# Four graph layers with picked neighbours: packing moved into second picks, GAT row factors in PSUM, graph loops written out

**Trace summary.** How to read it: one execution, slowest core, us unless ns; L and a number is a source line. 1 busy time by engine, 2 the same in 40 slices (tenths; PEclk the granted TensorE clock), 3 DMA queues, 4 the chain that set the end, 5 groups by cost and what they waited for, 6 DMA issues and landing times.

```text
span 2015.1 us, 30115 instructions
## 1 busy us (share of the span) xinstructions
PE 1717.1 (85%) x9380; PEld 1298.9 (64%) x9380; DVE 1440.8 (71%) x3526; ACT 1097.3 (54%) x1405; POOL 1517.1 (75%) x2191
## 2 busy tenths in 40 slices
PE   4776988968889888899889898897889998896877
PEld 2554775757657576577656687575765776575755
DVE  6875887658866788677876788677886688745631
ACT  6665556546555764556555565457645565542152
POOL 6888888888888887888888787888878888881000
PEclk9998999979999899999999989998999999996899
DMA  7232224232242323334233422423333432311010
GB/s 188 72 80 71 74 72 126 75 98 71 72 127 74 103 74 95 100 91 108 73 106 79 112 72 72 124 76 97 78 94 97 106 74 62 103 42 37 1 63 11
DMA packets 154182, 168.95 MB, mean 84 GB/s; under 512 B 103133, under 2 KB 120426, under 8 KB 154026
## 3 DMA queue, kind: packets, MB, share of 16 engines
q1 hardware_dynamic: 119594, 96.43, 17.6%
q0 software_dynamic: 34432, 70.59, 13.3%
HBM read 142.29 MB, written 4.19 MB: 73 GB/s over the span
## 4 chain that ended last, share of the span: by engine, by line
PE 49%; DVE 16%; issue 10%; ACT 9%; POOL 7%; DVEq 4%; DMA 2%; another core or an unknown queue 1%; SPq 0%; ACTq 0%; POOLq 0%
PE spare L901 8%; PE big L1003 8%; POOL gathered L567 6%; PE big L1081 5%; PE side L1113 4%; PE big L1097 4%; PE side L901 3%; DVE pooled L1313 3%; ACT hot L636 3%; PE big L927 3%; DVEq L73 2%; POOL pause L572 2%; ACT hot L639 2%; PE big L994 2%
## 5 line engine op out<-in xcount | busy, mean ns | idle before, releaser
L567 POOL DMA_INDIRECT gathered<-in_x_dram,rows x1076 | 1143.0, 1062 | 258.7 <-issue 176.2
L572 POOL MEMSET pause<- 32x256 bf16 x1076 | 369.3, 343 | 42.0
L901 PE MATMUL spare<-hot,x_part 128*128 128x512 f32 x1328 | 345.7, 415 | 41.7 <-DVE hot L1361 32.4
L901 PEld LDWEIGHTS spare<-hot,x_part 128*128 128x128 f32 x1328 | 257.6, 198 | 106.2 <-issue 45.5
L636 ACT ACTIVATE hot<-running,minus_count 128x2048 fp32r<-128x2048 bf16 (+1 forms) x131 | 250.8, 1914 | 82.1 <-PE spare L901 54.8
L639 ACT ACTIVATE hot<-hot,plus_one 128x2048 fp32r<-128x2048 f32 (+1 forms) x131 | 251.3, 1919 | 4.3
L1313 DVE TENSOR_REDUCE pooled<-gathered 128x128 f32<-128x2176 f32 (+2 forms) x56 | 217.8, 3889 | 24.1 <-DMA gathered<-in_x_dram,rows 21.5
L1003 PEld LDWEIGHTS big<-values,probs_t 128*128 128x128 f32 x1792 | 217.9, 198 | 8.8
L1003 PE MATMUL big<-values,probs_t 128*128 128x129 f32 x1792 | 220.8, 282 | 0.0
L901 PE MATMUL side<-hot,x_part 128*128 128x512 f32 x560 | 153.4, 424 | 57.9 <-ACT hot L639 39.4
L1361 DVE TENSOR_SCALAR hot<-running 128x2048 fp32r<-128x2048 bf16 (+1 forms) x131 | 169.6, 1317 | 32.3 <-PE spare L901 19.0
(11 more groups left out here) (201 smaller groups left out, 2579.1 us busy)
## 6 DMA issues: line engine op xcount, KB each, us to landing
adj_in<-in_adj_dram SPq DMA_DIRECT2D x128, 512.0 KB
gathered<-in_x_dram,rows POOLq DMA_INDIRECT x1076
xs<-in_x_dram SPq DMA_DIRECT2D x8, 512.0 KB
out_dram<-xs SPq DMA_DIRECT2D x8, 512.0 KB
adj_t<-adj_bf SPq DMA_TRANSPOSE x64
packed_t<-group_bits SPq DMA_TRANSPOSE x28
w_sb<-in_L_gnn_W_dram SPq DMA_DIRECT2D x1, 128.0 KB
w_sb<-in_L_gnn_W_dram SPq DMA_DIRECT2D x2, 64.0 KB
```

The costliest lines, as they stand in the source:

```text
L567: (late_gathered if late else rows_gathered[t % RING]).raised_by(pool.indirect_dma_start(out=gathered[:, t % RING, k * C:(k + 1) * C], out ...
L572: last = nc.gpsimd.memset(pause[quarter:quarter + 32, k // (4 * PAUSED), :], 0.0)
L901: last = nc.tensor.matmul(pick_bank(b, q), x_parts[part][:, m, :], hot[:, place_of(b, q, m), :], start=(m == 0 and part == 0), stop=(m == ...
```

**Timings so far.**

| | before |
|---|---|
| median of 3 runs (lowest, highest) | 2012.87 us (2008.79, 2013.88) |
| the profiled execution, its span | 2016.88 us, 2015.1 us |
| mean granted TensorE clock | 0.938 |
| busy: PE, PEld, DVE, ACT, POOL | 85%, 64%, 71%, 54%, 75% |
| chain that ended last: PE, DVE, issue, ACT, POOL | 49%, 16%, 10%, 9%, 7% |
| the two instruction queues | 1.31 + 0.62 MB for 30115 instructions |
| the four matmuls of the attention's queries, graphs 2 and 6 | in the windows at 790 and 1720 us |

**Reference program.**

```python
# layer 0: maximum over the first 25 neighbours (adj is 1024x1024, density 1/64)
scores = jnp.where(A != 0, -arange(N), -inf); vals, idx = top_k(scores, 25)
agg = where(valid, X[idx], -inf).max(axis=2)       # at least 0 where degree <= 25
out = relu(concat([X, agg]) @ W + b)
# layers 1 and 2: GAT
z = h @ W (+ b);  e = leaky_relu(s1[:, :, None] + s2[:, None, :], 0.2)
out = elu(softmax(where(adj > 0, e, NEG)) @ z)
# layer 3: attention and two graph steps
att = softmax((x @ att_W) @ x.T / sqrt(128) + where(adj == 1, 0, -1000))
for W, b in ((W0, b0), (W1, b1)): x = tanh(att @ (x @ W + b))
# each layer: x = layernorm(x + layer(x))
```

**Patch.** Three things at once. (1) `feed` on TensorE, the packing, moves from the head of its place into the middle of picks 1, 5 and 8, between their two chunks; on ScalarE the hot matrix of pick 1 is made ahead of the copy of the packed words. (2) The GAT row factors are written to both banks of `side` in PSUM instead of SBUF. For this the copy of the value sum goes ahead of the row factors, pick 6 goes to `spare`, its maximum is taken between the products 2 and 3, and counting begins after product 2 and does two tiles in each of the last two. (3) Every engine's loop over graphs is written out. Besides, at the head of attention ScalarE copies the projected values before it converts two tiles of the mask, and TensorE waits for the mask only after the scores' matmuls; the maximum of pick 9 is taken one tile earlier.

```diff
-BESIDE = (1, 5, 6, 8, 14)
+BESIDE = (1, 5, 8, 14)
...
-        row_gain = sb("row_gain", [P, N])
-        queries = row_gain
+        queries = sb("queries", [P, N])
...
+        gains = side[:, :]
...
# every engine (GpSimd: Fori(1, B))
-            with sp.Fori(0, LOOPED // 2) as two:
-                graph(two * 2, 0, True)
-                graph(two * 2 + 1, 1, True)
-            for b in range(LOOPED, B):
+            for b in range(B):
                 graph(b, b % 2, False)
...
# ScalarE, gat
-                row_gain_ready.raised_by(nc.scalar.activation(row_gain[:, :], low, ACT.Exp, scale=1.0 - NEG_SLOPE,
+                act.wait_ge(sum_psum.sem, sum_psum.at(b, layer))
+                sum_ready.raised_by(nc.scalar.copy(value_sum[:, 0:C], side[0:1, 512:512 + C]))
+                act.wait_ge(sum_ready.sem, sum_ready.at(b, layer))
+                row_gain_ready.raised_by(nc.scalar.activation(gains, low, ACT.Exp, scale=1.0 - NEG_SLOPE,
                                                               bias=row_shift[:, 0:1]))
                 value_gain_ready.raised_by(nc.scalar.activation(
                     values[:, :, C:C + 1].rearrange("p t a -> p (t a)"), col_gap[:, :], ACT.Exp))
-                act.wait_ge(sum_psum.sem, sum_psum.at(b, layer))
-                sum_ready.raised_by(nc.scalar.copy(value_sum[:, 0:C], side[0:1, 512:512 + C]))
...
# ScalarE, graph
                 feed(b, slot, 0, in_loop)
                 if exists(b, 1, B, in_loop):
                     make_hot(b + 1, 0)
+                    make_hot(b + 1, 1)
                 take_fed(b, 0, in_loop)
-                if exists(b, 1, B, in_loop):
-                    make_hot(b + 1, 1)
...
+                take_xw(b, 0, low_t)
                 for t in range(2):
                     narrow(b, t, place)
-                take_xw(b, 0, low_t)
...
# TensorE
+            def pick_around_feed(b, slot, q, layer, in_loop):
+                half = T // CHUNKS
+                pick_tiles(b + 1, q, range(half))
+                feed(b, slot, layer, in_loop)
+                pick_tiles(b + 1, q, range(half, T))
...
                     else:
-                        pe.wait_ge(sum_ready.sem, sum_ready.at(b, layer))
+                        spare_maxed(b + 1, 4)
                         pick(b + 1, 6)
...
+                        if layer == 2 and j >= T - 2 and t == HALF - 1 and exists(b, 1, B, in_loop):
+                            count(b + 1, 1 - slot, 1, 2 * j - T)
...
-                    if layer == 2 and exists(b, 1, B, in_loop):
-                        if j == 0:
-                            spare_maxed(b + 1, 4)
-                        count(b + 1, 1 - slot, 1, j)
+                    if layer == 2 and j >= 2 and exists(b, 1, B, in_loop):
+                        if j == 2:
+                            spare_maxed(b + 1, 6)
+                        count(b + 1, 1 - slot, 1, j - 2 if j < T - 2 else 2 * j - T + 1)
                 if layer == 1:
                     if exists(b, 1, B, in_loop):
-                        feed(b, slot, layer, in_loop)
                         spare_maxed(b + 1, 3)
                         pick(b + 1, 4)
-                        pick(b + 1, 5)
+                        pick_around_feed(b, slot, 5, layer, in_loop)
                 elif exists(b, 1, B, in_loop):
                     spare_counted(b + 1, 1)
-                    feed(b, slot, layer, in_loop)
                     pick(b + 1, 7)
                     spare_maxed(b + 1, 6)
-                    pick(b + 1, 8)
+                    pick_around_feed(b, slot, 8, layer, in_loop)
...
                 if exists(b, 1, B, in_loop):
-                    feed(b, slot, 0, in_loop)
                     pick(b + 1, 0)
                 pe.wait_ge(iso_ready.sem, iso_ready.at(b, 1))
                 if exists(b, 1, B, in_loop):
-                    pick(b + 1, 1)
+                    pick_around_feed(b, slot, 1, 0, in_loop)
...
-                        pe.wait_ge(adj_narrowed.sem, adj_narrowed.at(b, t + 1))
                         for half in halves:
                             nc.tensor.matmul((low, high)[t % 2][:, half], queries[:, t * P:(t + 1) * P],
                                              xt[:, half], start=True, stop=False, skip_group_check=True)
+                        pe.wait_ge(adj_narrowed.sem, adj_narrowed.at(b, t + 1))
...
# VectorE
                     gat_probs.raised_by(nc.vector.scalar_tensor_tensor(
-                        out=probs_t[:, j, :], in0=row_gain[:, :], scalar=col_gain[:, j:j + 1],
+                        out=probs_t[:, j, :], in0=gains, scalar=col_gain[:, j:j + 1],
                         in1=adj_t[slot][:, j, :], op0=ALU.max, op1=ALU.mult))
-                if picks:
-                    max_pick(b + 1, 2 if layer == 1 else 6)
+                    if picks and layer == 2 and j == 2:
+                        max_pick(b + 1, 6)
+                if picks and layer == 1:
+                    max_pick(b + 1, 2)
...
-                    if t == 5 and picks:
+                    if t == 4 and picks:
                         max_pick(b + 1, 9)
```

More of the change, by code:

```diff
@@ L172, in build_graph_layers @@
     GP = P // GROUP
-    LOOPED = B - 2
     TOP = tops(1)
-    assert C == P and T == 2 * HALF and LOOPED % 2 == 0
+    assert C == P and T == 2 * HALF
     x_rows = x.rearrange("b n c -> (b n) c")
@@ L266, in build_graph_layers @@
         b1_rep = work[:, 1, 0:P]
-        group_key_i = row_gain[:, 0:G].bitcast(I32)
+        group_key_i = queries[:, 0:G].bitcast(I32)
         values = sb("values", [P, T, C + 1])
@@ L576, in _ @@
                 gather(0, t)
-            with pool.Fori(1, B) as b:
+            for b in range(1, B):
                 for t in range(T):
```

**Effect.** Run time went down by 2.7%.

| | before | after |
|---|---|---|
| median (lowest, highest) | 2011.4 us (2008.79, 2013.88), 4 runs | 1955.82 us (1953.47, 1959.06), 4 runs |
| ratio, 95% interval | | 0.9725 (0.9703 to 0.9747) |
| span of the profiled execution | 2015.1 us | 1957.3 us |
| mean granted TensorE clock | 0.938 | 0.946 |
| from one graph's attention queries to the next's | 244, 231, 237, 233, 235, 229, 206 us | 229, 225, 224, 225, 227, 224, 200 us |

The kernel became faster by 55.6 us. The last row already holds all of it. The stretch of gathers is 1800.3 us long before and 1744.9 us after, 55.4 us less.

A forecast was written before the change was run, and what follows sets the result against it. The prediction took TensorE, busy 85% of the span, to set the pace, with GpSimd close behind at about 220 of 232 us a graph. Gains of 65 us, about half lost to new waits, net about 35 us: 1978 us, range 1945 to 2006.

The forecast's parts named there:

- Faster, 1978 us, between 1945 and 2006.: Whole kernel: predicted 1978 us, range 1945 to 2006 us, net gain about 35 us; chance of faster 0.84.
- GpSimd needs about 220 us a graph of 232: GpSimd's 140 gathers a graph, each 1.062 us plus 0.343 us pause and 0.164 us idle, need about 220 us.
- only some 12 us a graph can be won: GpSimd's slack in a graph of 232 us: about 12 us can be won before GpSimd becomes the limit.
- The gains in PSUM leave VectorE's products as long as they are.: GAT row factors in PSUM: VectorE's eight products a layer stay as long as they are; no gain counted.
- The packing fills TensorE's holes, 30 of 39.4 us.: Second chunk of picks 1, 5 and 8: packing runs in TensorE's 39.4 us of waits; 30 us counted.
- Pick 6 no longer waits for the value sum, 6 us: Pick 6, in another bank, no longer waits 7.6 us for the copy of the value sum; 6 us counted.
- the scores start earlier, 10 us: Head of attention: scores no longer wait for the first mask conversion; 10 of 10.9 us waited there counted.
- Later counting, 14 us.: Second attention layer: counting two tiles later gives ScalarE time, about 2 us in 7 graphs, 14 us.
- Loops, 5 us.: Written-out loops over graphs: straight code fetches no more instructions; 5 us counted for boundaries.
- New waits take about half of it back.: New waits on GpSimd's 220 us, later packed words and pick 6's maximum take about half of 65 us.
- the 65 us: Sum of the predicted gains from packing, pick 6, scores, counting and loops, before new waits are taken off.
- Slower, if packed words and late counting delay the key search.: VectorE's key search and gathers delayed, GpSimd loses 3 us in each of 7 graphs: 2030 us; slower's chance 0.08.

**Why the prediction was right in its direction and too small in its size.**

The main cause: two streams of nearly the same length bound the kernel, GpSimd's gathers on one side and the work of TensorE with the engines that feed it on the other, and the change shortened both. Neither half does it alone. The whole change except for the row factors in PSUM gave 0.9937 (0.9913 to 0.9961), the row factors in PSUM alone (with the moves they need) 0.9932 (0.9910 to 0.9955), and all together 0.9725 (0.9703 to 0.9747). Taken away from the changed kernel, the PSUM factors cost 43 us, the filled holes (the new places of the packing and the order at the head of attention) 29 us and the written-out loops 12 us (some 7, 10 and 7 us either way by the intervals), 84 us together where the gain is 55.6 us: a part is worth more beside the others, as the PSUM factors show with 43 us there and 14 us alone.

Why that is so can be estimated from the traces. GpSimd's side is its own time, which leaves out its waits for VectorE within its stretch of gathers, and what lies outside the stretch: 1761 + 215 = 1976 us before, 1720 + 212 = 1932 us after. TensorE's side is the span with the pause after each gather halved, where VectorE waits for no gather after the first graph: 1978 us before, 1904 us after. With the factors back in SBUF GpSimd's side is 1779 + 210 = 1989 us, and the span was 1991 us. With the factors in PSUM alone, GpSimd's side is 1730 + 214 = 1944 us and TensorE's at most some 1978 us, and the span was 1986 us. So each half left one side nearly as long as it had been.

Step by step:

- "Faster, 1978 us, between 1945 and 2006." It was faster, 1955.82 us, inside the range. The gain forecast was 35 us and the measured one 55.6 us. That the two are this near is in part luck: two errors, below, went opposite ways.
- "GpSimd needs about 220 us a graph of 232, so only some 12 us a graph can be won." Naming GpSimd as the second limit was right: with the pause after each gather halved, 128 columns for 256, the kernel before gained 1.6% and the changed one another 2.3%. The 220 us are the step that failed, twice. They were too low: without its waits for VectorE GpSimd needed 227 us a graph in the mean of the seven behind the first. The sum left out the idle time ahead of the pauses (42.0 us) and the gathers' waits for a pause (30.5 us), some 9 us a graph. And they were taken as fixed: the mean of a gather, 1.062 us, was read as its cost, but most gathers take 0.95 us, and the rest of the mean was time in which VectorE held them up. After the change GpSimd needs 221 us a graph, and with the factors put back in SBUF 229 us.
- "The gains in PSUM leave VectorE's products as long as they are." True (1281 and 1276 ns), and the wrong question. The part of the change that the sum gave nothing was the largest. Before, 55 gathers beside a product of two SBUF operands took about 1.78 us for 0.95, 45.9 us longer together; in the changed kernel none was held up beside a product. With the factors put back in SBUF and nothing else, 60 gathers were held up again, for 51.9 us, and the kernel took 1993.51 us, 2.2% more by the ratios.
- The same seen with the Trainium skill: its page "SBUF — State Buffer", section "Who interferes with whom", says that a VectorE instruction with two SBUF inputs contends with a GpSimd instruction that reads SBUF, and not with one that only writes it. The trace agrees on both sides, by that rule: the gathers, whose row lists lie in SBUF, were held up, while of 66 pause memsets that met such a product none was. The same section says that one with a single SBUF input outside the two-port modes doesn't contend; of 97 gathers beside the products with one operand in PSUM none was held up.
- "The packing fills TensorE's holes, 30 of 39.4 us." The wait for the second chunk fell from 39.4 to 10.1 us, 29.3 us. Right. The packing's own waits are gone as well (10.4 us of idle time ahead of it before, none after).
- "Pick 6 no longer waits for the value sum, 6 us; the scores start earlier, 10 us." The first wait, 7.6 us, is gone. The idle time ahead of the scores' matmuls fell from 15.8 to 6.5 us, 9.3 us. Both right.
- "Later counting, 14 us." Over-sized. It was read from a piece of 3.69 us on the chain whose cause the profile doesn't name. TensorE's idle time ahead of that line was 4.9 us in the whole kernel, which is all that could be had; in the changed kernel the matmul that took its place has no idle time ahead of it.
- "Loops, 5 us." Putting them back cost 12 us (0.6%, and the two intervals allow 0.3 to 1.0%), and two other kernels that differ in the loops alone are 13 us apart. The term was too small, though the reasoning that instruction fetches don't grow holds, 1.83 MB for 28604 instructions after, 1.93 MB for 30115 before. The traces with and without loops are 7.8 us apart; the three intervals between graphs that hold the end of an iteration are 9.1 us longer together, and the three others 0.9 us shorter.
- "New waits take about half of it back." This is where the net went wrong. For the terms that the 65 us hold, the waits took far more: with all of them in place and the factors in SBUF the kernel gained 0.6%, 13 us (8 to 17), because VectorE then waited 83.5 us for gathers where it had waited 21.5 us. The PSUM factors, counted as nothing, brought the rest, so the discount was too small and a gain was missing, and the two errors partly cancelled. With short pauses, which keep GpSimd out of the way, the whole change gives 69 us (58 to 80), near the 65 us; but that figure has the PSUM part in it too and proves no single term. In the changed kernel VectorE waits 43.7 us for gathers, and GpSimd holds 45% of the chain for 7%.
- "Slower, if packed words and late counting delay the key search." It did not happen: GpSimd's waits for its row lists are 11.2 us after and 13.2 us before, nearly all of them ahead of the first gather. The 2030 us given for it do not follow from its own terms either: 3 us in each of 7 graphs are 21 us, thus 2034 us.

The accounts close on GpSimd's side. Its stretch of gathers is 55.4 us shorter. Of that 40 us are its own time (34.2 us in the gathers, 9.5 us in pauses, less some 3 us more between them), and 15 us are shorter waits for VectorE (39.7 to 24.6 us). That the faster TensorE gave these 15 us is likely, as they go back up to 36.1 us with the packing and the head of attention put back, but other effects are not excluded.

What stays open: how the 29 us of the holes divide between the packing and the head of attention; what pick 6, its maximum and the later counting are worth without the PSUM factors; and what at the end of an iteration costs its 2 to 4 us. None of these was tried by itself.

**What to carry to other kernels.**

Where the mean of a GpSimd instruction lies above its median, look at what VectorE does beside the long ones; an operand moved to PSUM can give that time back though no instruction of VectorE gets shorter. Count the time between an engine's instructions as well as the instructions when you add up what a stream needs. With two streams joined by a small ring of buffers, read both directions of waiting: while they are nearly level, shortening either one alone pays a fraction, and the gains of parts don't add. To ask which stream is the limit, shorten one of them by a means that touches nothing else, before sizing a change to the other.

**What the runs showed of the hardware that was not expected.**

- An indirect gather's issue on GpSimd took 0.95 us, and 1.89 us in the stretch shown while VectorE ran products of two SBUF operands back to back. VectorE lost nothing in those meetings: its products took 1.27 to 1.31 us, with the operand in SBUF and in PSUM.
- The largest hold-up in the traces is another and still there, beside the making of the one-hot chunks on VectorE, one bf16 operand of SBUF to fp32r in SBUF. Some 80 gathers met one and lost 61.6 us before and 67.7 us after, and so did the write-only pauses, 39.1 and 28.6 us. No run removes it.
- Beside VectorE's sums over the keys gathers lost 2.7 us before and 9.4 us after. The other six traces have 3.6 to 5.1 us, with the packing moved and without, so nothing shows that the move did it.
